# Quantised attention with rings of six instead of four for exponentials and scaled probabilities

### What does this kernel compute?

```python
def quantize(x, width=8, frac=4):
    scale = float(2 ** frac)
    q = jnp.clip(jnp.round(x * scale), -128, 127) / scale
    return x + jax.lax.stop_gradient(q - x)

def _L1_attn_ref(x, Wq, Wkv, Wproj, bproj):
    # B = 4, N = 512, C = 128, H = 16, D = 8
    xq = quantize(x)
    q = jnp.einsum('bnc,oc->bno', xq, quantize(Wq)).reshape(B, N, H, D).transpose(0, 2, 1, 3)
    kv = jnp.einsum('bnc,oc->bno', xq, quantize(Wkv)).reshape(B, N, 2, H, D).transpose(2, 0, 3, 1, 4)
    k, v = (kv[0], kv[1])
    attn = jnp.einsum('bhnd,bhmd->bhnm', quantize(q), quantize(k))
    attn = jax.nn.softmax(quantize(attn * D ** (-0.5)), axis=-1)
    z = jnp.einsum('bhnm,bhmd->bhnd', quantize(quantize(attn)), quantize(v))
    z = z.transpose(0, 2, 1, 3).reshape(B, N, C)
    return jnp.einsum('bnc,oc->bno', quantize(z), quantize(Wproj)) + bproj
```

### What was edited?

The rings `Ed`, `Pb`, `dsum` and `drin` get six places in place of four, and the waits that guard them look back six units. `Ed` now takes the first 3072 columns of `shared_acf`, the next 1024 columns are left alone (`xTh`, the input of the experts of stage F, is put there while stage D still runs), and `Pb` takes the last 1536. The ring of the rounded scores `y8` keeps four places, and the order of the instructions on each engine is the same.

```diff
--- before.py
+++ after.py
@@ -60,6 +60,7 @@
 UNITS = T * H
 SLOTS = 2
 PREPARE_AT = (7, 9, 14, 16, 17)
+ED_RING = 6
 TURN_LAG = 7
 VM_AT = {0: (0, 1, 2, 3), 45: (4,), 47: (5,), 58: (6,), 74: (7,)}
 Z_AT = (74, 138)
@@ -347,8 +348,8 @@
         x2 = sb("x2", [P, T])
 
 
-        dsum = sb("dsum", [P, 4])
-        drin = sb("drin", [P, 4])
+        dsum = sb("dsum", [P, ED_RING])
+        drin = sb("drin", [P, ED_RING])
 
         kpT = sb("kpT", [P, SLOTS, P])
         vpT = sb("vpT", [P, SLOTS, P])
@@ -458,8 +459,9 @@
         Qmd = at([P, 2, S], BF16)
 
         at = carver(shared_acf)
-        Ed = at([P, 4, S], F32)
-        Pb = at([P, 4, S], BF16)
+        Ed = at([P, ED_RING, S], F32)
+        at([P, FA - ED_RING * S], F32)
+        Pb = at([P, ED_RING, S], BF16)
 
         at = carver(shared_bd)
         at([P, FB], F32)
@@ -902,7 +904,7 @@
                             if j >= 2:
                                 pe.wait_ge(rs["d_ptc"], j - 1)
                             for k in range(T):
-                                last = tr(bf_bank(2 + j % 2)[:, k * P:k * P + P], Pb[:, j % 4, k * P:k * P + P], ident_b)
+                                last = tr(bf_bank(2 + j % 2)[:, k * P:k * P + P], Pb[:, j % ED_RING, k * P:k * P + P], ident_b)
                             last.then_inc(rs["d_pT"], 1)
                         j = i - TURN_LAG - 2
                         if 0 <= j < 2 * UNITS and j % T == T - 1:
@@ -1134,10 +1136,10 @@
                         j = i - 1
                         if 0 <= j < 2 * UNITS:
                             act.wait_ge(*rounded(rs, j))
-                            if j >= 4:
-                                act.wait_ge(rs["d_p4"], j - 3)
-                            av(Ed[:, j % 4, :], y8[:, j % 4, :], ACT.Exp, scale=1.0 / GRID,
-                               accum_out=dsum[:, j % 4:j % 4 + 1]).then_inc(rs["d_exp"], 1)
+                            if j >= ED_RING:
+                                act.wait_ge(rs["d_p4"], j - ED_RING + 1)
+                            av(Ed[:, j % ED_RING, :], y8[:, j % 4, :], ACT.Exp, scale=1.0 / GRID,
+                               accum_out=dsum[:, j % ED_RING:j % ED_RING + 1]).then_inc(rs["d_exp"], 1)
                         pieces("D", i)
 
                     av(gelu_first[:], neghalf[:, 0:1], ACT.Gelu)
@@ -1501,9 +1503,9 @@
                         j = i - 4
                         if 0 <= j < 2 * UNITS:
                             dve.wait_ge(rs["d_exp"], j + 1)
-                            if j >= 4:
-                                dve.wait_ge(rs["d_p4"], j - 3)
-                            v.reciprocal(drin[:, j % 4:j % 4 + 1], dsum[:, j % 4:j % 4 + 1]).then_inc(rs["d_rin"], 1)
+                            if j >= ED_RING:
+                                dve.wait_ge(rs["d_p4"], j - ED_RING + 1)
+                            v.reciprocal(drin[:, j % ED_RING:j % ED_RING + 1], dsum[:, j % ED_RING:j % ED_RING + 1]).then_inc(rs["d_rin"], 1)
                         if i < 2 * UNITS and i not in ACT_ROUNDS:
                             dve.wait_ge(rs["d_s"], i + 1)
                             if i >= 4:
@@ -1655,9 +1657,9 @@
                         if j < 0:
                             return
                         pool.wait_ge(rs["d_rin"], j + 1)
-                        if j >= 4:
-                            pool.wait_ge(rs["d_pT"], j - 3)
-                        g.tensor_scalar(Pb[:, j % 4, :], Ed[:, j % 4, :], drin[:, j % 4:j % 4 + 1], 8.0,
+                        if j >= ED_RING:
+                            pool.wait_ge(rs["d_pT"], j - ED_RING + 1)
+                        g.tensor_scalar(Pb[:, j % ED_RING, :], Ed[:, j % ED_RING, :], drin[:, j % ED_RING:j % ED_RING + 1], 8.0,
                                         ALU.mult, ALU.add).then_inc(rs["d_p4"], 1)
 
                     for i in range(2 * UNITS):
```

### What did one profiled run look like?

The page is one execution under the profiler, slowest core; times in us unless marked ns, Lnnn a source line. Parts: engine busy times, 40 slices in busy tenths (PEclk is TensorE's granted clock), DMA queues, the critical chain, the costliest instruction groups (busy, mean ns, idle before and its releaser), DMA issues.

```text
span 1409.8 us, 22313 instructions
## 1 busy us (share of the span) xinstructions
PE 1237.4 (88%) x6737; PEld 761.8 (54%) x6827; DVE 964.1 (68%) x2613; ACT 787.5 (56%) x1563; POOL 636.5 (45%) x1019
## 2 busy tenths in 40 slices
PE   8899999997776678999889999999977777789997
PEld 3344566643444456777634445665434344567775
DVE  6676544466886667888775765445568866678887
ACT  2654344335986755666535543343368776566664
POOL 3223201104887655656622242011158876565554
PEclk9999999999999998999998999999999989899999
DMA  7000000000000011111100000000000000111111
GB/s 264 1 1 1 1 1 15 1 15 0 2 2 2 1 45 46 45 46 45 48 30 1 2 1 1 1 16 1 16 1 1 2 1 1 53 38 45 50 49 38
DMA packets 18153, 32.81 MB, mean 23 GB/s; under 512 B 1726, under 2 KB 6386, under 8 KB 17906
## 3 DMA queue, kind: packets, MB, share of 16 engines
q1 hardware_dynamic: 18034, 31.38, 7.0%
HBM read 30.32 MB, written 1.05 MB: 22 GB/s over the span
## 4 chain that ended last, share of the span: by engine, by line
PE 60%; POOL 13%; DVE 11%; issue 11%; ACT 4%; POOLq 0%; DVEq 0%; ACTq 0%; another core or an unknown queue 0%
POOL shared_acf L1660 7%; PE low_banks L801 4%; PE low_banks L938 3%; PE low_banks L939 3%; PE low_banks L940 3%; PE bank L773 3%; PE low_banks L852 3%; PE bank L760 2%; PE low_banks L878 2%; PE bank L861 2%; PE low_banks L848 2%; PE low_banks L880 2%; PE low_banks L879 2%; PE bank L823 2%; POOL xn L1603 2%
## 5 line engine op out<-in xcount | busy, mean ns | idle before, releaser
L1660 POOL TENSOR_SCALAR shared_acf<-shared_acf,drin 128x512 bf16<-128x512 f32 x256 | 178.7, 698 | 47.5 <-DVE drin L1506 26.8
L1139 ACT ACTIVATE shared_acf<-shared_bd 128x512 f32<-128x512 int8 x256 | 160.1, 627 | 52.4 <-POOL shared_acf L1660 48.3
L905 PE MATMUL low_banks<-cb,shared_acf 128*128 128x128 bf16 x1024 | 105.6, 229 | 71.0 <-POOL shared_acf L1660 40.8
L905 PEld LDWEIGHTS low_banks<-cb,shared_acf 128*128 128x128 bf16 x1024 | 73.2, 102 | 135.4 <-POOL shared_acf L1660 90.0
L1695 POOL TENSOR_SCALAR hidden_r<-hid_extra 128x512 fp32r<-128x512 f32 x128 | 110.2, 863 | 70.9 <-ACT hid_extra L1151 50.7
L1695 POOL TENSOR_SCALAR hidden_r<-shared_bd 128x512 fp32r<-128x512 f32 x128 | 97.4, 762 | 92.5 <-ACT shared_bd L1151 81.3
L1530 DVE TENSOR_TENSOR hidden_r<-hid_extra,hidden_r 128x512 fp32r<-128x512 f32 x128 | 101.2, 805 | 43.1 <-POOL hidden_r L1695 43.0
L938 PE MATMUL low_banks<-hidden_r,weights_r 128*128 128x512 f32 x256 | 105.9, 414 | 27.8 <-DVE hidden_r L1530 14.4
L1422 DVE CUSTOM_DVE_ANT_0 low_banks<-low_banks,cb 128x128 f32<-128x128 f32 (+3 forms) x256 | 118.7, 518 | 15.9 <-PE low_banks L720 15.6
L1498 DVE COPY shared_bd<-low_banks 128x512 bf16<-128x512 bf16 x256 | 105.5, 415 | 28.0 <-PE low_banks L905 25.3
L1530 DVE TENSOR_TENSOR hidden_r<-shared_bd,hidden_r 128x512 fp32r<-128x512 f32 x128 | 91.5, 715 | 22.0 <-POOL hidden_r L1695 22.0
(11 more groups left out here) (267 smaller groups left out, 3236.5 us busy)
## 6 DMA issues: line engine op xcount, KB each, us to landing
w1F<-in_f_w SPq DMA_DIRECT2D x40, 256.0 KB, 2.7
w2F<-in_f_w SPq DMA_DIRECT2D x40, 256.0 KB, 2.7
X<-in_x SPq DMA_DIRECT2D x4, 256.0 KB, 3.4
wBk<-in_b_wk SPq DMA_DIRECT2D x1, 1024.0 KB, 9.8
out<-shared_acf SPq DMA_DIRECT2D x4, 256.0 KB, 3.2
cb<-in_const_b SPq DMA_DIRECT2D x1, 864.0 KB, 14.5
cf<-in_const_f SPq DMA_DIRECT2D x1, 840.0 KB, 12.3
small<-in_w_small SPq DMA_DIRECT2D x1, 709.0 KB
```

The source lines that it names most:

```text
L905: last = tr(bf_bank(2 + j % 2)[:, k * P:k * P + P], Pb[:, j % 4, k * P:k * P + P], ident_b)
L1139: av(Ed[:, j % 4, :], y8[:, j % 4, :], ACT.Exp, scale=1.0 / GRID, accum_out=dsum[:, j % 4:j % 4 + 1]).then_inc(rs["d_exp"], 1)
L1660: g.tensor_scalar(Pb[:, j % 4, :], Ed[:, j % 4, :], drin[:, j % 4:j % 4 + 1], 8.0, ALU.mult, ALU.add).then_inc(rs["d_p4"], 1)
```

### How long did it take before?

| | |
|---|---|
| time, median of 3 runs | 1409.44 us (1409.15 to 1409.65) |
| the profiled execution's own time | 1411.54 us |
| its span | 1409.8 us |
| PE, DVE, ACT, POOL busy, of the span | 88%, 68%, 56%, 45% |
| mean granted TensorE clock | 0.97 of full speed |
| scaling on POOL (L1660) | 256 instructions, 178.7 us busy, idle before them 47.5 us |
| exponential on ACT (L1139) | 256 instructions, 160.1 us busy, idle before them 52.4 us |

### What was predicted before the run?

GpSimd was taken to bound the quantised attention, which runs twice; about 4 us of its 12.8 us idle time per half would return, 8 us in all: 1409.4 - 8 = 1401.5 us, range 1394 to 1408.5.

### Faster or slower?

New time over old: 0.996, so close to no change.

| | before | after |
|---|---|---|
| time, median of 8 runs each | 1409.3 us (1406.37 to 1411.2) | 1403.53 us (1400.94 to 1404.92) |
| span of the profiled execution | 1409.8 us | 1399.2 us |
| scaling on POOL, 256 instructions: busy, idle before | 178.7, 47.5 us | 179.4, 42.3 us |
| exponential on ACT, 256 instructions: busy, idle before | 160.1, 52.4 us | 159.4, 29.3 us |

The ratio is 0.996, with a 95% interval from 0.9951 to 0.9969: 5.8 us are won.

What follows compares the result with a forecast made beforehand.

Steps and rivals of the forecast that it cites:

- GpSimd sets the pace and the steady part wins nothing: Quantised attention, steady part: GpSimd holds 128 score tiles to about 0.98 us each, so ScalarE's waits there cost nothing.
- the gain comes through the pieces: Where other work is mixed in: ScalarE's 24.1 us of waits delay its pieces, then VectorE; shortening this wins GpSimd idle time.
- other idle time stays: Quantised attention: GpSimd's 2.33 us behind VectorE's residual and statistics stays, having no ScalarE in it; its ready work grows no deeper.
- The size: Both halves of the quantised attention: about 4 us of 12.8 us GpSimd idle time won per half, 8 us in all.
- what the lead takes from each stall: Mixed-in stretches: two more places let ScalarE go up to two tiles, about 1.5 us, ahead, shortening each such stall.
- VectorE's waits before the three casts: First half: VectorE waits 4.0 us there for ScalarE's late pieces; the longer lead should shorten such stalls.
- The maximum's wait: First half: VectorE waits 2.0 us before the maximum, whose scores need a ScalarE copy; the lead should shorten such stalls.
- The prediction's strongest rival: VectorE's reciprocals set every stall, only the casts' share returns: 1409.5 us or a little over; within 0.2% 0.22, slower 0.05.

### Why was the prediction right, and where it was too large?

**The cause.** The kernel became 5.8 us faster (ratio 0.996, interval 0.9951 to 0.9969) because ScalarE's pieces of other work no longer come late behind an exponential that waits for a free place. One place more is enough: with five places for exponentials alone the kernel took 1401.5 us, with six 1401.2, with seven 1402.5, each beside 1407.7 for the kernel before. With six places for scaled probabilities and reciprocals alone it took 1408.4. In the traces the quantised attention took 144.2 to 146.1 us in a round with five, six or seven places for exponentials, and 147.0 to 148.9 us with four in the old order. With four places everywhere and ScalarE's pieces put ahead of the exponential of their step the kernel took 1404.7 beside 1409.1; this interval (0.9958 to 0.9979) overlaps that of the change, so whether the order alone would bring all of the gain stays open.

**That GpSimd sets the pace and the steady part wins nothing: right.** Where no pieces are mixed in, eight groups of four units took 31.46 us before and 31.5 us after, though ScalarE's waits for a place in the whole stage of the first round fell from 24.1 to 10.1 us. In this part those waits were slack.

**That the gain comes through the pieces: right, with one way more.** The prediction followed a chain: ScalarE waits for a place, its piece waits behind it, VectorE waits for the piece, the reciprocal comes late and GpSimd stands idle. The first of three casts, in which VectorE widens what a piece of ScalarE has rounded (L1026), shows it. In the timelines of before, ScalarE (ACT), TensorE (PE) and VectorE (DVE) did this:

```profile
363.75 0.63 ACT L1139 ACTIVATE shared_acf<-shared_bd 128x512 f32<-128x512 int8 x1 [0.81 <-POOL shared_acf L1660]
...
366.12 0.39 PE L636 MATMUL bank<-shared_bd,wD 128*128 128x512 bf16 x1
...
368.31 0.58 ACT L1026 ACTIVATE shared_bd<-bank 128x512 int8<-128x512 f32 x1
...
368.93 0.52 DVE L1288 CAST shared_bd<-shared_bd 128x512 bf16<-128x512 int8 x1 [2.06 <-ACT shared_bd L1026]
```

With the change, in the same three timelines:

```profile
361.42 0.63 ACT L1141 ACTIVATE shared_acf<-shared_bd 128x512 f32<-128x512 int8 x1 [1.45 <-DVE shared_bd L1513]
...
364.82 0.38 PE L638 MATMUL bank<-shared_bd,wD 128*128 128x512 bf16 x1
...
365.93 0.60 ACT L1028 ACTIVATE shared_bd<-bank 128x512 int8<-128x512 f32 x1
...
366.56 0.82 DVE L1290 CAST shared_bd<-shared_bd 128x512 bf16<-128x512 int8 x1 [1.02 <-ACT shared_bd L1028]
```

The first line is the fifth exponential ahead of the piece; from there to the piece ScalarE worked without a gap in both. Before, this exponential waited 0.81 us for a place; with the change it waits for scores that VectorE rounds, and starts 1.06 us earlier, counted from the first scaling of the stage. The product that the piece reads ended at 366.51 us before, and ScalarE took it up 1.80 us later; with the change it ended at 365.20 us and was taken up 0.73 us later. VectorE's wait fell from 2.06 to 1.02 us, and GpSimd's stall of 0.90 us behind it is gone.

The pieces reach GpSimd by a second way, which the prediction did not have: TensorE waits for them too. GpSimd masks the queries of each head, and for that it waits until TensorE has made the scores of two heads before. In the stretch of the cross-attention TensorE waits for ScalarE's copy ahead of these scores (0.81 us before, 0.68 us with the change), and the copy came 1.8 us earlier, counted from the first scaling; 0.9 us of this had been won before. GpSimd's timeline before (two lines), and with the change (one):

```profile
437.98 0.69 POOL L1679 TENSOR_SCALAR shared_bd<-shared_bd,cf 128x512 bf16<-128x512 bf16 x1 [1.33 <-PE bank L897]
...
447.02 0.69 POOL L1679 TENSOR_SCALAR shared_bd<-shared_bd,cf 128x512 bf16<-128x512 bf16 x1 [0.46 <-PE low_banks L897]
```

```profile
434.91 0.69 POOL L1681 TENSOR_SCALAR shared_bd<-shared_bd,cf 128x512 bf16<-128x512 bf16 x1 [0.46 <-PE bank L899]
```

Within the stage these waits fell from 1.8 to 0.5 us in the first round and from 1.4 to 0.5 us in the second.

**That other idle time stays: right.** The stall of 2.33 us behind VectorE's residual and statistics is 2.33 us still; VectorE works through it without a gap, and no ScalarE is in it.

**The size: too large by over a third, 8 us for 5.8.** The term that was mis-sized is what the lead takes from each stall. The prediction let two places shorten each by about 1.5 us and counted 4 us for each round, all of it waits for reciprocals. These fell by 2.2 us in the first round (12.8 to 10.6) and by 3.4 us in the second. The stalls behind the second and third cast stayed at 0.27 us each in the first round, and the one behind the maximum of the cross-attention at 0.7 us. That the sum is not further off is in part luck: another 2.3 us came from the masking's waits for TensorE, which it did not hold, and about 1.4 us went back in longer instructions and small gaps, so that the stage shrank by 3.0 and 3.6 us.

The second place gives nothing, because the lead soon ends at something else. Ahead of the first cast it ends at the scores that VectorE rounds: the exponential shown above waited for them 0.52 us with five places and 1.45 us with six, and started at the same moment of the stage within 0.1 us. At the second cast it ends at the piece's own input, on ScalarE's timeline with the change:

```profile
369.49 0.60 ACT L1028 ACTIVATE shared_bd<-bank 128x512 int8<-128x512 f32 x1 [0.16 <-PE bank L638]
```

ScalarE is early here and waits 0.16 us for TensorE's product. So VectorE's waits before the three casts fell from 4.0 to 2.8 us and not further, with five, six and seven places alike. The maximum's wait fell from 2.0 to 1.8 us in the changed kernel's trace, and to between 1.2 and 1.4 us in those with five, six and seven places for exponentials alone.

A further share came from the gate of the second mixture of experts, which the prediction had not counted by itself. There ScalarE makes two copies and four sums of squares in one step. ScalarE's and GpSimd's timelines before, and with the change:

```profile
461.90 0.63 ACT L1139 ACTIVATE shared_acf<-shared_bd 128x512 f32<-128x512 int8 x1 [0.85 <-POOL shared_acf L1660]
...
467.59 0.69 POOL L1660 TENSOR_SCALAR shared_acf<-shared_acf,drin 128x512 bf16<-128x512 f32 x1 [1.85 <-DVE drin L1506]
```

```profile
458.25 0.60 ACT L1004 ACTIVATE hidden_r<-bank 128x512 fp32r<-128x512 f32 x1 [1.48 <-PE bank L618]
...
463.30 0.70 POOL L1662 TENSOR_SCALAR shared_acf<-shared_acf,drin 128x512 bf16<-128x512 f32 x1 [0.76 <-DVE drin L1508]
```

Before, the copies stood right behind an exponential that waited 0.85 us for a place; with the change the first copy waits for TensorE's product instead. The stall fell from 1.85 to 0.76 us, of which 0.8 us are left as gain, as the scaling ahead of it took 1.01 us in place of 0.70. Casts, masking and gate thus brought about 0.8, 1.3 and 0.8 us of the first round's 3.0, and 1.5, 0.9 and 0.8 us of the second round's 3.6.

**The other side.** The prediction's strongest rival was that VectorE's reciprocals, and not ScalarE's lead, set every stall, so that nothing is won. This did not happen, but it holds for most of what is left: the stalls of 2.33 and 0.99 us are VectorE's residual with its statistics and its ranking, and no ring of exponentials reaches them. The stall of 1.90 us behind the gating is only in part VectorE's own, as the timeline of before shows:

```profile
470.35 0.47 DVE L1365 SCALAR_TENSOR_TENSOR gexp<-gtop,gexp 128x64 f32<-128x64 f32 x1 [0.78 <-ACT gexp L983]
```

VectorE waits there 0.78 us for an exponential of the gate, itself a piece of ScalarE. The stall stayed at 1.90 us with five, six and seven places, and fell to 1.65 us in the kernel with the pieces ahead.

The Trainium skill, Perfetto Trace Analysis, Identifying Performance Opportunities, says that a gap that repeats on the engine that should be busy can mean too little buffer space. The traces bear this out in part: space took 3.0 and 3.6 us from the stage in the two rounds, and only in the ring of exponentials.

### What carries over to other kernels?

A wait for a buffer that stands long in the list of waits (24.1 us here) can be mostly slack where the engine that frees the buffer sets the pace; its cost is what stands behind it in the same program order, here pieces, most of them 0.6 us long, that other engines need. Split a ring by who waits on it before enlarging it, add one place at a time, and look for the next wait (scores, a piece's own input) that ends the lead. Moving such pieces ahead of the exponential of their step gave 4.4 us with no memory at all.

### What did the runs show that was not expected?

One place was worth as much as two or three: 1401.5, 1401.2 and 1402.5 us with five, six and seven, all within each other's intervals, while ScalarE's waits for a place in the first round fell from 17.0 to 10.5 to 1.5 us. How the kinds of pieces (casts, cross-attention and gate) share the 4.4 us of the kernel with the pieces ahead was not separated.
